# Four stages of a transformer: the opening of the kernel in another order, with the ternary scales computed in two parts

## The diff under test

The list of calls of each engine is put in another order, and `ternary_scales` is called twice: for the first two matrices from four columns, and for the third from two. TensorE adds the sums in two matmuls accordingly. On ScalarE the integers' copy `q_bf(0, 0)` stands ahead of the third matrix's magnitudes, and the third matrix's rounds and final writes come later. On VectorE `ternary12_clip(1, 1)` stands ahead of `q_dequant(0, 1)`, and the third matrix's clips come later. On GpSimd the low half of the context comes behind four of the six `bit_low`. The fillers of TensorE are distributed differently.

```diff
--- before.py
+++ after.py
@@ -529,10 +529,11 @@
                 last.then_inc(S["bit_mm"], 1)
 
             def bit_down(b, c):
-                if c == 0:
+                if b == 0 and c == 0:
+                    pe.wait_ge(S["w3_ready"], 1)
+                    pe.wait_ge(S["prep_lo"], 6)
+                elif b == 0 and c == BIT_FULL:
                     pe.wait_ge(S["w3_ready"], 2)
-                    if b == 0:
-                        pe.wait_ge(S["prep_lo"], 6)
                 pe.wait_ge(S["bit_hi"], BIT_CHUNKS * b + c + 1)
                 if stacked(b, c):
                     pe.wait_ge(S["bit_lo_rest"], b)
@@ -863,6 +864,8 @@
 
             def prep_unit(k):
 
+                if k == 5:
+                    pe.wait_ge(S["gamma_inv"], 2)
                 if k == 6:
                     pe.wait_ge(S["q_wscale"], 2)
                 u = PREP_ORDER[k]
@@ -890,19 +893,22 @@
             q_piece(0, 0)
             keep_busy(28, "pt")
             q_spread_weight_scales(0, 0)
-            keep_busy(8, "pt")
+            keep_busy(3, "pt")
+            pe.wait_ge(S["abs_done"], 4)
+            pe.matmul(bank["u"][:, 0:4], ones[:, :], gsum[:, 0:4], start=True, stop=True).then_inc(S["gamma_mm"], 1)
             q_piece(1, 0)
+            keep_busy(4, "pt")
+            q_piece(2, 0)
+            keep_busy(9, "pt")
+            q_piece(3, 0)
+            prep_unit(0)
+            prep_unit(1)
+            q_piece(4, 0)
             pe.wait_ge(S["abs_done"], 6)
-            pe.matmul(bank["u"][:, 0:6], ones[:, :], gsum[:, :], start=True, stop=True).then_inc(S["gamma_mm"], 1)
-            q_piece(2, 0)
-            prep_unit(0)
-            keep_busy(7, "pt")
-            q_piece(3, 0)
-            prep_unit(1)
-            keep_busy(4, "pt")
-            q_piece(4, 0)
+            pe.wait_ge(S["gamma_inv"], 1)
+            pe.matmul(bank["u"][:, 4:6], ones[:, :], gsum[:, 4:6], start=True, stop=True).then_inc(S["gamma_mm"], 1)
             prep_unit(2)
-            keep_busy(14, "pt")
+            keep_busy(9, "pt")
             q_spread_weight_scales(0, 1)
             keep_busy(5, "pt")
             q_piece(5, 0)
@@ -1153,8 +1159,7 @@
 
             def ternary12_round(j, k):
 
-                if (j, k) == (0, 0):
-                    act.wait_ge(S["gamma_inv"], 1)
+                act.wait_ge(S["gamma_inv"], 1)
                 w = w12_raw[:, k, j * BIT:(j + 1) * BIT]
                 act.activation(w, w, ACT.Identity, scale=inv[:, j:j + 1], bias=magic[:, 0:1]
                                ).then_inc(S["bit_r12"], 1)
@@ -1166,6 +1171,7 @@
                                ).then_inc(S["w12_ready"], 1)
 
             def ternary3_round(part):
+                act.wait_ge(S["gamma_inv"], 2)
                 if part == 1:
                     act.wait_ge(S["w3_twice"], 16)
                 w = w3_raw[:, 0:BIT_FULL, :] if part == 0 else w3_raw[:, BIT_FULL, :]
@@ -1185,16 +1191,15 @@
                 act.wait_ge(S[f"w12_in{k}"], 16)
                 for j in range(2):
                     magnitudes12(j, k)
-            act.wait_ge(S["w3_in"], 32)
-            magnitudes(w3[:, 0:BIT_FULL, :], w3_raw[:, 0:BIT_FULL, :], 4)
-            magnitudes(w3[0:BIT_REST, BIT_FULL, :], w3_raw[0:BIT_REST, BIT_FULL, :], 5)
             q_bf(0, 0)
             q_wscale(0, 0)
             ternary12_round(0, 0)
+            act.wait_ge(S["w3_in"], 32)
+            magnitudes(w3[0:BIT_REST, BIT_FULL, :], w3_raw[0:BIT_REST, BIT_FULL, :], 5)
             q_tanh(0)
             ternary12_round(0, 1)
+            magnitudes(w3[:, 0:BIT_FULL, :], w3_raw[:, 0:BIT_FULL, :], 4)
             prep_hi(0)
-            ternary3_round(0)
             prep_hi(1)
             ternary12_round(1, 0)
             ternary12_done(0, 0)
@@ -1204,16 +1209,15 @@
             q_bf(0, 1)
             ternary12_done(0, 1)
             prep_hi(3)
-            ternary3_done(0)
+            ternary3_round(0)
             ternary12_done(1, 0)
-            ternary3_round(1)
             prep_hi(4)
             prep_hi(5)
             prep_hi(6)
-            mask_row(0)
             ternary12_done(1, 1)
             ln_hi(0, "lnb", xt_hi)
-            ctx_split_hi(0)
+            ternary3_done(0)
+            ternary3_round(1)
             bit_sig(0, 0)
             ternary3_done(1)
             bit_sig(0, 1)
@@ -1222,12 +1226,14 @@
             bit_high(0, 1)
             bit_sig(0, 3)
             bit_high(0, 2)
-            ffn_weights_hi(0)
+            mask_row(0)
+            ctx_split_hi(0)
             bit_sig(0, 4)
             bit_high(0, 3)
             bit_sig(0, 5)
             bit_high(0, 4)
             bit_high(0, 5)
+            ffn_weights_hi(0)
             prep_hi(7)
             ffn_weights_hi(1)
             prep_hi(8)
@@ -1387,13 +1393,13 @@
             q_root1(0)
             q_round(0, 1, 0)
             power(0, "lnb")
-            pool.wait_ge(S["ctx_hi"], 1)
-            pool.tensor_tensor(cx_lo[:, :, :], cx[:, :, :], f32(cx_hi[:, :, :]), ALU.subtract)
-            pool.tensor_tensor(cxT_lo[:, :], cxT[:, :], f32(cxT_hi[:, :]), ALU.subtract).then_inc(S["ctx_lo"], 1)
             bit_low(0, 0)
             bit_low(0, 1)
             bit_low(0, 2)
             bit_low(0, 3)
+            pool.wait_ge(S["ctx_hi"], 1)
+            pool.tensor_tensor(cx_lo[:, :, :], cx[:, :, :], f32(cx_hi[:, :, :]), ALU.subtract)
+            pool.tensor_tensor(cxT_lo[:, :], cxT[:, :], f32(cxT_hi[:, :]), ALU.subtract).then_inc(S["ctx_lo"], 1)
             bit_low(0, 4)
             bit_low(0, 5)
             lnq_power(1, 2)
@@ -1906,14 +1912,15 @@
                 dve.scalar_tensor_tensor(out=lo, in0=prep_bank(k)[:, :], scalar=-SCALE if u % 2 == 0 else 1.0,
                                          in1=f32(hi), op0=ALU.mult, op1=ALU.subtract).then_inc(S["prep_lo"], 1)
 
-            def ternary_scales():
-
-                dve.wait_ge(S["gamma_mm"], 1)
-                link(dve.tensor_scalar(gam[:, :], bank["u"][:, 0:6], 1.0 / (BIT * D), None, ALU.mult))
-                pairs = gam[:, :].rearrange("p (j k) -> p j k", k=2)
-                link(dve.tensor_tensor(inv[:, :], pairs[:, :, 0], pairs[:, :, 1], ALU.add))
-                link(dve.tensor_scalar(inv[:, :], inv[:, :], BIT_EPS, None, ALU.add))
-                dve.reciprocal(inv[:, :], inv[:, :]).then_inc(S["gamma_inv"], 1)
+            def ternary_scales(part):
+
+                dve.wait_ge(S["gamma_mm"], part + 1)
+                cols, of = ((slice(0, 4), slice(0, 2)), (slice(4, 6), slice(2, 3)))[part]
+                link(dve.tensor_scalar(gam[:, cols], bank["u"][:, cols], 1.0 / (BIT * D), None, ALU.mult))
+                pairs = gam[:, cols].rearrange("p (j k) -> p j k", k=2)
+                link(dve.tensor_tensor(inv[:, of], pairs[:, :, 0], pairs[:, :, 1], ALU.add))
+                link(dve.tensor_scalar(inv[:, of], inv[:, of], BIT_EPS, None, ALU.add))
+                dve.reciprocal(inv[:, of], inv[:, of]).then_inc(S["gamma_inv"], 1)
 
             def ternary12_clip(j, k):
 
@@ -1938,34 +1945,35 @@
             q_rowmax(0, 0, slice(0, 4))
             q_scales(0, 0)
             q_round_w0(0)
+            ternary_scales(0)
             q_bf_w(0)
-            ternary_scales()
             q_dequant(0, 0).then_inc(S["q_hs"], 1)
             q_half_product(0)
             q_silu(0)
             ternary12_clip(0, 0)
             q_ratio1(0)
+            ternary12_clip(0, 1)
             prep_lo(0)
-            ternary12_clip(0, 1)
             q_scaled_w(0, 1)
             q_scaled_x(0, 1)
             q_rowmax(0, 1, slice(0, 4))
             q_scales(0, 1)
             q_round_w0(1)
             prep_lo(1)
-            ternary3_clip(0)
+            ternary_scales(1)
             ternary12_clip(1, 0)
+            ternary12_clip(1, 1)
             q_dequant(0, 1).then_inc(S["q_out"], 1)
             q_residual0()
             ln_stats_of(0, "lnb")
             prep_lo(2)
             ln_apply(0, "lnb")
-            ternary12_clip(1, 1)
-            ternary3_clip(1)
             prep_lo(3)
+            ternary3_clip(0)
             ln_lo(0, "lnb", xt_hi, xt_lo)
             prep_lo(4)
             prep_lo(5)
+            ternary3_clip(1)
             bit_act(0, 0)
             bit_act(0, 1)
             prep_lo(6)
```

## The computation

```python
x = x + smooth_quant_expert(_layernorm(x), fside, ctx)        # int8 linear, silu(gate)*up, int8 linear
x = x + bit_ffn(_layernorm(x), w1, w2, w3)                    # below
x = x + cross_attention(_layernorm(x), ctx, mask, Wq, Wk, Wv, Wo)   # 16 heads of 128
x = x + shared_and_routed_ffn(_layernorm(x), ...)             # 1024 + 128 hidden, top-2 router

def _quantize(w):
    gamma = jnp.mean(jnp.abs(w))
    return jnp.clip(jnp.round(w / (gamma + EPS)), -1.0, 1.0)
def bit_ffn(x, w1, w2, w3):                                   # w1, w2: 704x256, w3: 256x704
    x1, x2 = x @ _quantize(w1).T, x @ _quantize(w2).T
    return (jax.nn.sigmoid(x1) * x2) @ _quantize(w3).T

def _smooth_quant_linear(x, w):
    s = jnp.sqrt(max(amax(|x|, axis=0), EPS) / max(amax(|w|, axis=0), EPS))
    xs, ws = x / s, w * s
    # rows scaled to +-127 and rounded, multiplied, and scaled back
    return x_q @ w_q.T * x_scale * w_scale.T
```

## Baseline

| what | value |
|---|---|
| time, median of 3 runs | 390.81 us (390.16 to 391.75) |
| profiled execution, span from first to last instruction | 388.6 us |
| TensorE busy | 377.2 us, 97% of the span |
| VectorE busy | 298.9 us, 77% |
| ScalarE busy | 233.3 us, 60% |
| GpSimd busy | 162.4 us, 42% |
| TensorE busy from 14 to 34 us | 16.39 of 20 us |
| TensorE busy from 34 to 44 us | 10.00 of 10 us |
| granted TensorE clock | 0.999 of full speed |

### Its profile

How to read it: one execution, slowest core, us unless ns; L and a number is a source line. 1 busy time by engine, 2 the same in 40 slices (tenths; PEclk the granted TensorE clock), 3 DMA queues, 4 the chain that set the end, 5 groups by cost and what they waited for, 6 DMA issues and landing times.

```text
span 388.6 us, 8397 instructions
## 1 busy us (share of the span) xinstructions
PE 377.2 (97%) x2972; PEld 357.0 (92%) x2972; DVE 298.9 (77%) x978; ACT 233.3 (60%) x616; POOL 162.4 (42%) x260
## 2 busy tenths in 40 slices
PE   7898999999999999999999999999999999999996
PEld 6787898999899999999999999999999999999896
DVE  4687989889967889888767989887767876666644
ACT  1797787776644466766554466766554676664332
POOL 2113676875633343344543345245343333332232
PEclk9999999999999999999999999999999999999999
DMA  7999200000000200000000200000000000000000
GB/s 264 320 338 392 99 32 0 3 2 0 3 2 0 66 20 3 2 1 3 1 29 2 59 1 2 0 3 3 1 29 2 0 3 0 3 0 2 21 10 27
DMA packets 15193, 16.93 MB, mean 44 GB/s; under 512 B 1584, under 2 KB 14128, under 8 KB 15152
## 3 DMA queue, kind: packets, MB, share of 16 engines
q1 hardware_dynamic: 15152, 16.40, 13.2%
HBM read 15.34 MB, written 1.05 MB: 42 GB/s over the span
## 4 chain that ended last, share of the span: by engine, by line
PE 80%; DVE 8%; ACT 4%; DMA 3%; issue 2%; SPq 2%; POOL 1%; DVEq 0%; POOLq 0%
PE bank_qa L409 12%; PE bank_o L662 7%; PE bank_s L607 7%; PE bank_pt L627 7%; PE bank_u L643 7%; PE bank_s L409 5%; PE bank_o L666 4%; PE bank_s L615 3%; PE bank_u L647 3%; PE bank_s L526 3%; DMA wq_raw<-in_wqT 3%; PE bank_pt L409 3%; PE bank_u L747 3%; PE bank_pt L526 2%; PE bank_x L418 1%
## 5 line engine op out<-in xcount | busy, mean ns | idle before, releaser
L1312 POOL TENSOR_SCALAR prob<-prob,row_inv,valid_b 128x256 f32<-128x256 f32 x128 | 70.3, 559 | 84.9 <-DVE row_inv L1682 84.9
L1008 ACT ACTIVATE prob<-prob,row_min 128x256 f32<-128x256 f32 x128 | 64.2, 503 | 39.7 <-DVE row_min L1674 39.6
L1687 DVE TENSOR_TENSOR pt_lo<-bank_pt,pt_hi 128x512 fp32r<-128x512 f32 x64 | 43.9, 686 | 14.9 <-ACT pt_hi L961 14.9
L1674 DVE CUSTOM_DVE_ANT_0 prob<-bank_s,masked 128x256 f32<-128x256 f32 x128 | 48.5, 418 | 0.9 <-ACT masked L990 0.6
L1323 POOL TENSOR_TENSOR act_lo<-act_raw,act_hi 128x256 fp32r<-128x256 f32 x32 | 24.2, 755 | 44.4 <-ACT act_hi L1075 44.2
L961 ACT ACTIVATE pt_hi<-bank_pt 128x512 fp32r<-128x512 f32 x64 | 37.6, 587 | 4.1 <-PE bank_pt L627 3.8
L627 PE MATMUL bank_pt<-ident,prob 128*128 128x128 f32 x256 | 39.2, 274 | 0.4 <-POOL prob L1312 0.3
L607 PE MATMUL bank_s<-cxT_hi,qa_hi 128*128 128x256 f32 x128 | 37.9, 319 | 0.0
L409 PE MATMUL bank_qa<-xt_hi,a_hi 128*128 128x256 f32 x126 | 35.6, 283 | 0.0
L409 PE MATMUL bank_qa<-xt_lo,a_hi 128*128 128x256 f32 x126 | 35.5, 282 | 0.0
L409 PE MATMUL bank_qa<-xt_hi,a_lo 128*128 128x256 f32 x126 | 35.5, 281 | 0.0
(11 more groups left out here) (323 smaller groups left out, 1195.8 us busy)
## 6 DMA issues: line engine op xcount, KB each, us to landing
wq_raw<-in_wqT SPq DMA_DIRECT2D x4, 512.0 KB, 7.9
wo_raw<-in_wo SPq DMA_DIRECT2D x4, 512.0 KB, 8.8
w_raw<-in_w12T SPq DMA_DIRECT2D x2, 704.0 KB, 7.7
gate_raw<-in_gateT SPq DMA_DIRECT2D x2, 576.0 KB, 8.5
up_raw<-in_upT SPq DMA_DIRECT2D x2, 576.0 KB, 10.3
down_raw<-in_downT SPq DMA_DIRECT2D x2, 576.0 KB, 12.3
x<-in_x SPq DMA_DIRECT2D x4, 256.0 KB, 5.7
guT<-in_guT SPq DMA_DIRECT2D x4, 256.0 KB, 4.4
```

The source lines that it names most:

```text
L1008: act.activation(row, row, ACT.Exp, scale=-1.0, bias=row_min[:, h % 2, t:t + 1], accum_out=row_sum[:, h % 2, t:t + 1]).then_inc(S["s_exp"], 1)
L1312: pool.tensor_scalar(row, row, row_inv[:, h % 2, t:t + 1], valid_b[:, 0:1], ALU.mult, ALU.mult).then_inc(S["s_norm"], 1)
L1674: dve.tensor_tensor_reduce(out=prob[:, h % 2, t, :], in0=src[:, t * T:(t + 1) * T], in1=masked[:, :], scale=1.0, scalar=3.0e38, op0=ALU.ad ...
L1687: dve.tensor_tensor(pt_lo[:, :, cols], bank["pt"][:, :].rearrange("p (s t) -> p s t", s=2), f32(pt_hi[:, :, cols]), ALU.subtract).then_inc ...
```

## Forecast, written ahead of the run

TensorE, busy for 97% of the span, was the bound, so the opening could only move its gapless start. Summing 1.5 - 0.2 - 0.7 to about 0.6 to 0.8 us off 390.8 gave 390.0 us, range 388.7 to 391.1.

## Timing with the edit

About level: a run takes 0.42% less time than it did.

| kernel | time, median | ratio to the kernel before, timed beside it | span of the profiled execution |
|---|---|---|---|
| before | 390.54 us (389.80 to 391.76, 11 runs) | 1 | 388.6 us |
| changed | 388.88 us (388.69 to 389.95, 11 runs) | 0.9958 (0.9944 to 0.9973) | 387.3 us |

The changed kernel is 1.66 us faster, between 1.1 and 2.2 us by the interval. The two profiled executions lie 1.3 us apart.

A forecast was written before the change was run, and what follows sets the result against it.

The forecast's parts named there:

- The danger it named: Ternary layer: GpSimd's subtractions and the third matrix's rounds delay it by more than the opening gains, giving 391.5 us.
- The integers' copy, 1.1 us earlier: Opening, ScalarE: integers copied before the third matrix's sums bring the int8 product and chain to batch 0's LayerNorm 1.1 us earlier.
- TensorE's idle time there was only 0.41 us: Behind the LayerNorm's transposes: earlier clip frees 0.6 us more, but nine fillers stay and TensorE idled only 0.41 us.
- The third matrix's clip ahead of the low half, 0.2 us back: Start of the ternary layer: third matrix's clip, now ahead of VectorE's low half, takes back about 0.2 us.
- The context's subtractions, 0.7 us given back: Ternary layer: two GpSimd subtractions, 0.74 us each, between the low halves of chunks 3 and 4 stall about 0.7 us.

## Review

### Why the prediction held in range and direction, and where its sum missed

**The measured gain and its main cause.** The change makes the kernel 1.66 us faster (388.88 against 390.54 us, ratio 0.9958, 0.9944 to 0.9973). The main cause is ScalarE's earlier copy of the rounded integers, which pays because, with the ternary scales computed in two parts, TensorE no longer adds the third matrix's sums ahead of the int8 product. The second is VectorE's last clip of the first two ternary matrices, now ahead of the second dequantising. With the third matrix's sums put back ahead of the copy, batch 0's ternary layer began 1.08 us later and the kernel took 390.09 us, ratio 0.9988. With the clip put back behind the LayerNorm's apply the layer began 0.73 us later, 0.63 us of it by the clip, and the kernel took 389.42 us, ratio 0.9982. With both put back it began 1.80 us later and the kernel took 390.56 us, ratio 1.0005: no gain is left.

**What was forecast.** The time was put at 390.0 us from 390.8 us, with a range of 388.7 to 391.1 us, and most likely within 0.5%. The direction and the range hold, the range narrowly: 388.88 us lies 0.2 us above its lower end. The gain was twice as large as the forecast 0.6 to 0.8 us. Both larger errors of the sum, below, point the same way. The danger it named, that the subtractions on GpSimd and the third matrix's rounds delay the layer by more than the opening gains, did not come: the layer began 2.33 us earlier and took 0.9 us longer.

**The integers' copy, 1.1 us earlier: right.** The prediction had the copy, and the chain behind it, some 1.1 us earlier. It began at 15.15 us instead of 16.20 us, and with the third matrix's sums put back ahead of it the product started 1.08 us later. Moving the copy alone in the kernel before cost 1.3 us of span and gave a ratio of 1.0048, because TensorE then waited 2.60 us for all six sums ahead of the product. The prediction counted the scales of two matrices only as work that fills gaps on VectorE. That the third matrix's sums leave TensorE's list ahead of the product is a condition of the gain. Whether adding all six sums behind the product would do as well was not tried. The Trainium skill's page "TensorE: Matmul & The Clock Gate" has strict first-in first-out queues for the other engines in its table of specifications; the kernel before agrees, where ScalarE's copy came 1.1 us after its integers were ready, behind sums that this copy does not need.

**"TensorE's idle time there was only 0.41 us": the step that was mis-sized.** The prediction took the idle time printed beside the ternary layer's first matmul as all that the clip's earlier place could give, because nine filler matmuls stand in front of that matmul. In the kernel before the fillers are listed from 32.40 to 33.55 us and the layer begins at 33.96 us, but ends of matmuls are modelled. In the changed kernel the same nine fillers are listed to 32.01 us and the layer begins at 31.80 us. From the start of the LayerNorm's transposes to the layer's first matmul it took 2.16 us before and 1.53 us after, so 0.63 us were to be had. With the clip alone put back it was 2.16 us again.

**A term that the sum did not have.** The second dequantising started 0.55 us behind the end of its product in the kernel before, and 0.12 us in the changed one: 0.43 us more. This stall was in the trace of the kernel before, and the prediction has no term for it. It was there in all three traces with the old order of VectorE's list and in none of the five with the new one. What makes it stays open. Waiting for the product does not: with the last clip put back VectorE waited 0.35 us and dequantised 0.13 us behind the product. Its place in the list does not either, as far as tried: with four empty instructions at the head of the old list the stall was 0.54 us. That the third matrix's clip next to it plays a part was not tried.

**The third matrix's clip ahead of the low half, 0.2 us back: about 0.1 us.** VectorE now clips a part of the third matrix ahead of the low half of the LayerNorm's output. The low half's matmuls start 0.72 us behind the layer's start, in the kernel before 0.63 us.

**The context's subtractions, 0.7 us given back: right.** GpSimd's two subtractions for the context, now between the low halves of the ternary layer's chunks 3 and 4, made TensorE wait 0.45 us for chunk 4. With them behind all six low halves TensorE left the layer 0.74 us earlier and the kernel took 388.36 us, ratio 0.9950. Most of it reached the end: 0.6 us of span.

**The sum in these sizes.** The layer begins 2.33 us earlier counted from a common moment, the start of the transposes of the first weight scales: 1.20 at the int8 product, 0.43 for the stall, 0.63 for the clip, 0.07 in between. Of the 1.20 us, 1.08 are the copy's place and 0.1 are not attributed. Within the layer 0.9 us are given back, of which the subtractions are 0.74 us. That leaves 1.4 us, and the spans from the same moment differ by 1.4 us. The timed 1.66 us contains this in its interval.

**What the clock adds.** Some executions of the kernel before lost time to TensorE's clock, and the prediction has no term for it. In a profile of the kernel before with four empty instructions added, the clock was granted at half, 1.2 GHz, for some 3 us after TensorE's wait of 1.51 us for the sums. The Trainium skill, in "TensorE: Matmul & The Clock Gate", Part 1, tells of a gate that passes 4 of 8 pulses, which agrees with the 0.50 recorded. TensorE's next transposes on the way to the layer began 1.4 us later than in the kernel before, 0.2 us of that being the longer wait. The kernel before itself was granted 0.995 or 0.996 over the span in 11 of 53 later executions, which took 390.77 to 392.12 us; the median of the others was 390.0 us in one comparison and 390.1 us in the other. The changed kernel and its four variants were granted 0.998 or more in all of 54. So what these five share keeps clear of the lower clock; which part of the change does it is not shown. For the eleven times of the kernel before beside the changed kernel the clock is not recorded. Three of them lie apart, at 391.43 to 391.76 us; an estimate that takes these three for such executions puts the median of the rest at 390.3 us and the gain at 1.5 us, near the 1.4 us of the traces. What sets off the drop stays open. It is not the length of this one wait: with the third matrix's sums put back ahead of the copy TensorE waited 1.31 us, and with the clip put back too 1.41 us, both longer than the 1.26 us of the kernel before, and none of these 24 executions had the lower clock.

### What to carry to other kernels

In an opening where one engine does background work between steps of a chain, ask of every call in its list whether the next step of the chain waits behind it, and look at the other lists too: the copy moved ahead won 1.1 us once TensorE's list no longer had all six sums ahead of the product, and lost 1.3 us of span without that. Work moved off the opening lands somewhere: place it behind the last piece of a pipelined stage, not between its pieces, where two subtractions of 0.74 us cost 0.74 us. When TensorE runs fillers, measure a wait between the starts of real work, since the idle time printed beside a matmul hangs on modelled ends: it read 0.41 us here where 0.63 us were to be had.

### What the runs showed of the hardware

- The granted TensorE clock fell to half (0.53, then 0.50) in one profile after a wait of 1.51 us in the opening and came back past 20 us. In a profile of the copy moved alone a wait of 2.60 us, at nearly the same moment, cost no clock (0.999 over the span), while 8 of 12 executions of that same kernel were granted 0.994 to 0.996. So one and the same kernel runs with and without the lower clock, and the difference was about 0.9 us there (medians 392.46 and 391.55 us) and 1.6 us in the kernel before (391.64 and 390.00 us in one comparison).
- VectorE's second dequantising started 0.12 to 0.13 us behind its product with one order of its list and 0.54 to 0.55 us with the other, each time alike in several profiles, and the trace names no cause.
- The start of the transposes of the first weight scales lay between 13.27 and 13.55 us in the eight profiles; starts are better compared from such a moment than from the start of the span.
